# Graph attention and a 30-step feed-forward: x1 is formed on VectorE, statistics of two tiles are joined, maxima are kept negated

## What was changed

- VectorE forms x1 with two passes with a constant and two SBUF operands: xres + min(exp(att), 1), then + max(att, 0). The result is x1 + 1; the surplus 1 is taken out of the feed-forward's constant (`c_less_1`), and the statistics are not moved by it but for the mean, which is used with it. POOL's two additions, VectorE's pass over `neg` and ScalarE's relu go. The passes run at lag 8, where POOL's second addition ran.
- The maxima are kept negated: scores are negated under the mask, the minimum is taken, the leaky relu is a minimum, and the exponential has scale -1. The separate negation goes.
- One bn_stats over the two tiles of a graph, read interleaved, gives the mean and the sum of squares of each; the four bn_aggr of a graph go. The scales that this moves are put into `eps_t`, `gain_t` and `gw`.
- The edge flag is multiplied in the attended product, and the separate product `rnorm` goes.
- SyncE waits for the statistics of x1 and no longer for the aggregation. Setup has two more small VectorE steps, and a tile `spare` that nothing uses is declared ahead of `x1_sb`.

```diff
--- before.py
+++ after.py
@@ -36,7 +36,7 @@
 BATCHES = ROWS // (P * UT * UNITS)
 SLOTS = BATCHES * STEPS * UNITS
 
-SETUP_STEPS = 4 + 5 + 4 * CB + 4
+SETUP_STEPS = 4 + 6 + 1 + 4 * CB + 4
 
 
 DT = 3
@@ -106,8 +106,7 @@
 
         xin = sb("xin", [P, 2, NB, C])
         xres = sb("xres", [P, 2, NB, C])
-        g_st = sb("g_st", [P, 2, NB, 6])
-        g_mv = sb("g_mv", [P, 2, NB, 2])
+        g_st = sb("g_st", [P, 2, NB, 3])
         g_ve = sb("g_ve", [P, 2, NB])
         g_rstd = sb("g_rstd", [P, 2, NB])
         hn = sb("hn", [P, 2, NB, C])
@@ -115,21 +114,19 @@
         sd = sb("sd", [P, NB, 8, 4])
         lr = sb("lr", [16, 2, N], F32R)
         rh = sb("rh", [16, 2, HEADS, N], F32R)
-        mx = sb("mx", [P, 2, HEADS])
-        mxl = sb("mxl", [P, 2, HEADS])
+        neg_mx = sb("neg_mx", [P, 2, HEADS])
         nmx = sb("nmx", [P, 2, HEADS])
         rs = sb("rs", [P, 4, HEADS])
-        rcp = sb("rcp", [P, 2, HEADS])
-        rnorm = sb("rnorm", [P, 4, HEADS])
+        rcp = sb("rcp", [P, 4, HEADS])
         neg = sb("neg", [P, 2, NB, C])
-        x_st = sb("x_st", [P, 2, NB, 6])
-        x_mv2 = sb("x_mv2", [P, 2, NB, 2])
+        x_st = sb("x_st", [P, 2, NB, 3])
         x_ve = sb("x_ve", [P, 2, NB])
         x_rs = sb("x_rs", [P, 2, NB])
 
-        x_mv = sb("x_mv", [P, HALVES, 2])
+        x_mean = sb("x_mean", [P, HALVES])
         x_rstd = sb("x_rstd", [P, HALVES])
 
+        spare = sb("spare", [P, 176])
         x1_sb = sb("x1_sb", [P, 2, UNITS, UF])
         st = sb("st", [P, UNITS, UT, 3])
         ve = sb("ve", [P, UNITS, UT])
@@ -152,6 +149,7 @@
         g_hi = sb("g_hi", [P, GR, UT, CB, P], F32R)
         g_lo = sb("g_lo", [P, GR, UT, CB, P], F32R)
         x_shift = sb("x_shift", [P, HALVES])
+        c_less_1 = sb("c_less_1", [P, C])
         rstd_g = sb("rstd_g", [P, UNITS, UT])
         ps = ctx.enter_context(nc.psum_tensor("ps", [P, 8, 512], F32))
 
...
@@ -264,7 +257,7 @@
                     sp.dma_start(xin[:, r], graph(x, k, g)).then_inc(s_xin[r], 16)
                 if live(0):
                     g, r = j, j % 2
-                    freed(sp, s_xmv, k * GBODY + g - 1)
+                    freed(sp, s_xbn, k * GBODY + g - 1)
                     sp.sem_inc(passed["sp"], 1)
                     freed(sp, s_x1st[r], 16 * (2 * k + g // 2))
                     sp.sem_inc(passed["sp"], 1)
@@ -305,43 +298,30 @@
                                         fill=1.0, base=-HEADS * q, pattern=[[-1, HEADS]],
                                         channel_multiplier=1).then_inc(s_id, 1)
             nc.gpsimd.memset(exponent[:], -0.5).then_inc(s_id, 1)
-            nc.gpsimd.memset(eps_t[:], EPS).then_inc(s_id, 1)
-            nc.gpsimd.memset(gain_t[:], GAIN).then_inc(s_id, 1)
+            nc.gpsimd.memset(eps_t[:], EPS * C).then_inc(s_id, 1)
+            nc.gpsimd.memset(gain_t[:], GAIN * ROOT).then_inc(s_id, 1)
             nc.gpsimd.memset(avg[:], 1.0 / C).then_inc(s_id, 1)
             nc.gpsimd.memset(eps_sum[:], EPS * C).then_inc(s_id, 1)
             pool.wait_ge(s_id, 12)
 
             def slot(k, j, live):
-                if live(8) and j % 2 == 0:
-
-                    g = (j - 8) // 2
-                    r = g % 2
-                    pool.wait_ge(s_el, k * GBODY + g + 1)
-                    nc.gpsimd.tensor_tensor(xres[:, r], xres[:, r], att[:, g % GBODY], ALU.add).then_inc(s_x1, 1)
                 if live(-8) and j % 2 == 0:
 
                     g = (j + 8) // 2
                     r = g % 2
-                    pool.wait_ge(s_gmv, k * GBODY + g + 1)
-                    nc.gpsimd.tensor_tensor(g_ve[:, r], g_mv[:, r, :, 1], eps_t[:, 0:NB],
+                    pool.wait_ge(s_gbn, k * GBODY + g + 1)
+                    nc.gpsimd.tensor_tensor(g_ve[:, r], g_st[:, r, :, 2], eps_t[:, 0:NB],
                                             ALU.add).then_inc(s_gve, 1)
                     pool.wait_ge(s_gve, k * GBODY + g + 1)
                     nc.gpsimd.tensor_tensor(g_rstd[:, r], g_ve[:, r], exponent[:, 0:NB],
                                             ALU.pow).then_inc(s_grs, 1)
-                if live(7) and j % 2 == 1:
-
-                    g = (j - 7) // 2
-                    r = g % 2
-                    pool.wait_ge(s_neg, k * GBODY + g + 1)
-                    pool.wait_ge(s_xres[r], 16 * (2 * k + g // 2 + 1))
-                    nc.gpsimd.tensor_tensor(xres[:, r], xres[:, r], neg[:, r], ALU.add).then_inc(s_el, 1)
                 if live(9) and j % 2 == 1:
 
                     g = (j - 9) // 2
                     r = g % 2
-                    pool.wait_ge(s_xmv, k * GBODY + g + 1)
-                    nc.gpsimd.tensor_copy(x_mv[:, bass.ds(k * HBODY + 2 * g, NB)], x_mv2[:, r]).then_inc(s_xmc, 1)
-                    nc.gpsimd.tensor_tensor(x_ve[:, r], x_mv2[:, r, :, 1], eps_t[:, 0:NB],
+                    pool.wait_ge(s_xbn, k * GBODY + g + 1)
+                    nc.gpsimd.tensor_copy(x_mean[:, bass.ds(k * HBODY + 2 * g, NB)], x_st[:, r, :, 1]).then_inc(s_xmc, 1)
+                    nc.gpsimd.tensor_tensor(x_ve[:, r], x_st[:, r, :, 2], eps_t[:, 0:NB],
                                             ALU.add).then_inc(s_xve, 1)
                     pool.wait_ge(s_xve, k * GBODY + g + 1)
                     nc.gpsimd.tensor_tensor(x_rs[:, r], x_ve[:, r], exponent[:, 0:NB],
@@ -350,7 +330,7 @@
                     nc.gpsimd.tensor_tensor(x_rstd[:, bass.ds(k * HBODY + 2 * g, NB)], x_rs[:, r],
                                             gain_t[:, 0:NB], ALU.mult).then_inc(s_xrg, 1)
 
-            scan_slots(pool, HALVES, HBODY, (-8, 7, 8, 9), slot, peeled=2)
+            scan_slots(pool, HALVES, HBODY, (-8, 9), slot, peeled=2)
 
             def power(k, u, last_step):
 
@@ -379,7 +359,7 @@
 
                         buf, u = with_c
                         t = x1_sb[:, buf, u, j // 2 * C:(j // 2 + 1) * C]
-                        nc.gpsimd.tensor_tensor(t, t, c_sum[:].unsqueeze(1), ALU.add).then_inc(f_c, 1)
+                        nc.gpsimd.tensor_tensor(t, t, c_less_1[:].unsqueeze(1), ALU.add).then_inc(f_c, 1)
 
             for b in range(BATCHES):
                 first = b * STEPS
@@ -558,7 +538,7 @@
                     freed(act, s_rcp, k * HBODY + s - 3)
                     for h in range(HEADS):
                         last = nc.scalar.activation(em[:, s % ER, h], em[:, s % ER, h], ACT.Exp,
-                                                    bias=nmx[:, r, h:h + 1],
+                                                    bias=nmx[:, r, h:h + 1], scale=-1.0,
                                                     accum_out=rs[:, s % 4, h:h + 1])
                     last.then_inc(s_exp, 1)
                 if live(-6) and j % 2 == 0:
@@ -593,8 +573,7 @@
                     r = g % 2
                     act.wait_ge(s_att, k * HBODY + 2 * g + 2)
                     freed(act, s_x1, k * GBODY + g - 1)
-                    nc.scalar.activation(neg[:, r], att[:, g % GBODY], ACT.Exp)
-                    nc.scalar.activation(att[:, g % GBODY], att[:, g % GBODY], ACT.Relu).then_inc(s_ex, 1)
+                    nc.scalar.activation(neg[:, r], att[:, g % GBODY], ACT.Exp).then_inc(s_ex, 1)
 
             scan_slots(act, HALVES, HBODY, (-6, -4, -3, 0, 2, 5), slot, peeled=2)
 
@@ -693,6 +672,9 @@
             n = step(V.tensor_tensor(c_sum[:], ps[:, 2, 0:C], b_bc[:], ALU.add))
             dve.wait_ge(s_set, n)
             step(V.tensor_scalar(c_bc[:], c_sum[:], GAIN, None, ALU.mult))
+            step(V.tensor_scalar(c_less_1[:], c_sum[:], -1.0, None, ALU.add))
+            n = step(V.tensor_scalar(gw[:, :, 0:C], gw[:, :, 0:C], ROOT, None, ALU.mult))
+            dve.wait_ge(s_set, n)
             for k in range(CB):
                 for side in range(2):
                     n = step(V.tensor_tensor(prod[:], gw[:, k, 0:C].rearrange("p (h d) -> p h d", h=HEADS),
@@ -715,35 +697,34 @@
                     s, r = j, j % 2
                     dve.wait_ge(s_e, h0 + s + 1)
                     freed(dve, s_te, h0 + s - ER + 1)
-                    freed(dve, s_mxl, h0 + s - 1)
+                    freed(dve, s_nmx, h0 + s - 1)
                     dve.sem_inc(passed["dve"], 1)
                     for h in range(HEADS):
                         last = V.tensor_tensor_reduce(out=em[:, s % ER, h],
                                                       in0=ps_e[:, h // 2, (h % 2) * N:(h % 2 + 1) * N],
-                                                      in1=mask[:, s % NB], scale=1.0, scalar=-3e38,
-                                                      op0=ALU.add, op1=ALU.max, accum_out=mx[:, r, h:h + 1])
+                                                      in1=mask[:, s % NB], scale=-1.0, scalar=3e38,
+                                                      op0=ALU.add, op1=ALU.min, accum_out=neg_mx[:, r, h:h + 1])
                     last.then_inc(s_ttr, 1)
                 if live(4):
 
                     s = j - 4
                     i, g4 = s % NB, (s // NB) % GBODY
```

(137 more changed lines are left out.)

## The program it belongs to

```python
import jax
import jax.numpy as jnp

def _layernorm(x, axis=-1, eps=1e-5):
    m = jnp.mean(x, axis=axis, keepdims=True)
    v = jnp.var(x, axis=axis, keepdims=True)
    return (x - m) / jnp.sqrt(v + eps)

# x (64, 256, 256); adj (256, 256) int, about 1.6% ones; W (256, 256); a (4, 128)
def _L0_gnn_ref(h, adj, W, a):
    Wh = (h @ W).reshape(h.shape[0], h.shape[1], N_H, D_F)      # N_H 4, D_F 64
    a_src, a_dst = (a[:, :D_F], a[:, D_F:])
    s_src = jnp.einsum('bnhd,hd->bnh', Wh, a_src)
    s_dst = jnp.einsum('bnhd,hd->bnh', Wh, a_dst)
    e = s_src[:, :, None, :] + s_dst[:, None, :, :]
    e = jnp.where(e > 0, e, NEG_SLOPE * e)                      # 0.2
    e = jnp.where((adj != 0)[None, :, :, None], e, -jnp.inf)
    alpha = jnp.nan_to_num(jax.nn.softmax(e, axis=2), nan=0.0)
    h_out = jnp.einsum('bijh,bjhd->bihd', alpha, Wh)
    return jax.nn.elu(h_out.reshape(h.shape[0], h.shape[1], N_H * D_F))

def step(h, _):                                                 # 30 times
    h = h + 0.01 * jnp.tanh(h)
    h = h * jax.nn.sigmoid(h)
    h = layernorm(h, ln_w, ln_b)
    h = jnp.einsum('bsc,dc->bsd', h, W) + b
    return (h, None)

x = x + _L0_gnn_ref(_layernorm(x, axis=-1), adj, L0_gnn_W, L0_gnn_a)
x = x + _L0_ffn_ref(_layernorm(x, axis=-1), ...)                # scan of step
```

## The kernel as it stood

| | |
|---|---|
| time, median of 3 runs | 4477.55 us (4477.11 to 4486.31) |
| profiled execution | 4480.06 us, span 4478.3 us |
| busy share of the span: TensorE, VectorE, ScalarE, POOL | 97%, 96%, 84%, 80% |
| granted TensorE clock, mean | 0.981 |
| POOL additions that form x1, from 100 to 500 us | L337 mean 1271 ns, L320 mean 1426 ns |
| ScalarE relu of the attended product, same stretch | L597 mean 613 ns |
| bn_stats of one tile (128x256), same stretch | L782 413 ns, L791 396 ns |
| negation of the maxima, same stretch | L746 mean 235 ns |

### Its profile

How to read it: one execution, slowest core, us unless ns; L and a number is a source line. 1 busy time by engine, 2 the same in 40 slices (tenths; PEclk the granted TensorE clock), 3 DMA queues, 4 the chain that set the end, 5 groups by cost and what they waited for, 6 DMA issues and landing times.

```text
span 4478.3 us, 106719 instructions
## 1 busy us (share of the span) xinstructions
PE 4338.5 (97%) x36300; PEld 4242.8 (95%) x36300; DVE 4315.8 (96%) x9305; ACT 3758.0 (84%) x5762; POOL 3568.8 (80%) x2592
## 2 busy tenths in 40 slices
PE   7999997999999999999999999999999999999999
PEld 6888886899999999999999999999999999999999
DVE  7999997899999998999999989999999899999999
ACT  6888887888888888888888888888888888888887
POOL 2444444899888888998888889988888799888887
PEclk9999997999999999999999999999999999999999
DMA  2222222100000002000000020000000100000001
GB/s 63 66 68 70 70 70 91 39 0 0 0 0 0 0 0 75 0 0 0 0 0 0 0 75 0 0 0 0 0 0 0 38 0 0 0 0 0 0 0 38
DMA packets 87709, 85.56 MB, mean 19 GB/s; under 512 B 4721, under 2 KB 87537, under 8 KB 87665
## 3 DMA queue, kind: packets, MB, share of 16 engines
q1 hardware_dynamic: 87664, 85.08, 6.0%
HBM read 51.51 MB, written 33.55 MB: 19 GB/s over the span
## 4 chain that ended last, share of the span: by engine, by line
PE 84%; DVE 7%; issue 5%; ACT 3%; DVEq 0%; DMA 0%; POOL 0%; SPq 0%; ACTq 0%; POOLq 0%
PE ps L502 57%; PE ps L520 18%; PE ps L533 3%; DVE x_sb L721 2%; PE ps L449 2%; ACT state L611 1%; PE ps L484 1%; ACT g_hi L625 1%; DVE x_st L782 1%; PE ps L437 1%; DVE x_sb L743 1%; DVE g_st L791 1%; PE ps L426 0%; DVE nmx L746 0%; DVE mxl L741 0%
## 5 line engine op out<-in xcount | busy, mean ns | idle before, releaser
L377 POOL TENSOR_TENSOR state<-state,th 128x1024 f32<-128x1024 f32 x960 | 2290.7, 2408 | 58.2 <-ACT th L648 58.2
L502 PE MATMUL ps<-w_hi,g_hi 128*128 128x256 f32 x7680 | 2217.0, 289 | 0.0
L502 PE MATMUL ps<-w_lo,g_hi 128*128 128x256 f32 x7680 | 2132.2, 278 | 0.0
L502 PE MATMUL ps<-w_hi,g_lo 128*128 128x256 f32 x7680 | 2128.4, 277 | 0.0
L847 DVE SCALAR_TENSOR_TENSOR state<-ps,rstd,c_bc 128x256 f32<-128x256 f32 x3712 | 1539.8, 477 | 52.0 <-PE ps L502 19.5
L625 ACT ACTIVATE g_hi<-ps 128x1024 fp32r<-128x1024 f32 x960 | 988.5, 1030 | 559.4 <-PE ps L520 559.4
L502 PEld LDWEIGHTS ps<-w_lo,g_hi 128*128 128x128 f32 x7680 | 1447.3, 188 | 0.0
L502 PEld LDWEIGHTS ps<-w_hi,g_hi 128*128 128x128 f32 x7680 | 1445.7, 188 | 0.1
L502 PEld LDWEIGHTS ps<-w_hi,g_lo 128*128 128x128 f32 x7680 | 1443.8, 188 | 0.0
L837 DVE BATCH_NORM_STATS2 st<-state 128x6 f32<-128x512 f32 x1920 | 1271.3, 704 | 14.9 <-ACT state L630 14.9
L520 PE MATMUL ps<-ident,state 128*128 128x128 f32 x7680 | 997.3, 273 | 27.4 <-ACT state L630 27.4
(11 more groups left out here) (84 smaller groups left out, 2909.0 us busy)
## 6 DMA issues: line engine op xcount, KB each, us to landing
xin<-in_x SPq DMA_DIRECT2D x64, 256.0 KB, 2.7
xres<-in_x SPq DMA_DIRECT2D x64, 256.0 KB, 2.6
x_scratch<-xres SPq DMA_DIRECT2D x64, 256.0 KB, 2.2
x_sb<-x_scratch SPq DMA_DIRECT2D x32, 512.0 KB, 8.7
out<-x_sb SPq DMA_DIRECT2D x32, 512.0 KB, 2.9
gw<-in_L_gnn_W SPq DMA_DIRECT2D x1, 256.0 KB, 2.8
a_bc<-in_L_gnn_a SPq DMA_DIRECT2D x1, 256.0 KB, 4.1
adj_i<-in_adj SPq DMA_DIRECT2D x1, 256.0 KB, 4.3
```

The costliest lines, as they stand in the source:

```text
L377: nc.gpsimd.tensor_tensor(state[:, j], state[:, j], th[:, j % TR], ALU.add).then_inc(f_u, 1)
L502: last = nc.tensor.matmul(ps[:, q + t // 2, t % 2 * C:(t % 2 + 1) * C], g[:, r, t, c], w[:, c], start=(n == 0), stop=(n == len(parts) - 1))
```

## A guess before measuring

VectorE was taken to bound the attention stage, with TensorE close behind. Of 1.65 us a graph saved, 1.1 would show: 70 us over 64 graphs, plus 1 us setup, so 4477.5 - 70 + 1 = 4408 us, range 4384 to 4442.

## Measured

The edit saved 2.3% of the run time.

The kernel after takes 4372.1 us (median of 4 runs, 4370.5 to 4381.48) against 4477.33 us before: ratio 0.977, 95% interval 0.9758 to 0.9782.

The account below looks back on a forecast made before the run.

Parts of the forecast that it names:

- Step 1: Attention stage: VectorE is the tight engine, 145.75 of 150 us busy, against 139.41 for TensorE and 129.28 for ScalarE.
- Step 2: VectorE in attention: 1.8 us of holds and 1.3 us of work go, 1.45 us is added; net 1.65 us a graph.
- Step 3: TensorE in attention: busy share at clock 0.92 leaves 0.8 us; with a small clock rise a graph takes 10.2 us.
- the cap: Attention stage: TensorE's busy share limits the shown saving to 1.1 us a graph of VectorE's 1.65 us.
- The slower rival: Attention: new passes collide with POOL's small powers, path to next scores 0.2 us a graph beyond saving; 4490 us, slower 0.03.

## Looking back

### Why the prediction was right on VectorE and wrong on the size

The prediction said 70 us faster, 4408 us, with 4442 us as the slow edge of its range and 4384 as the fast one. The kernel took 4372.1 us, 105 us less than the 4477.33 us before. The direction was right; the size was not.

**The main cause.** In the kernel before, POOL's two additions of 128x512 ran at the same time as VectorE instructions that they held up: a leaky relu over 128x1024 took 2.33 us in place of 1.22, and a product over 128x4 took 0.90 us in place of 0.21. The other addition, over that product, is this row of the kernel before, and the product started at 401.81:

```profile
401.41 1.27 POOL L337 TENSOR_TENSOR xres<-xres,neg 128x512 f32<-128x512 f32 x1 [3.47 <-DVE neg L774]
```

In the kernel after, no VectorE instruction is held in that way. This alone is worth 84.6 of the 105 us: the kernel before with nothing removed and only two waits added, so that POOL's additions start after that product, took 4402.74 us against 4487.3 us. With the two additions cut from 512 to 8 elements it took 4399.25 us against 4484.75 us, the same gain. The kernel after with one addition of 128x512 a graph put in took 4430.04 us, some 48 us more by the ratios to the kernel before (0.9878 and 0.977). The remaining 20 us are the operations that left VectorE: with joined statistics, negated maxima and the edge flag in the attended product, but x1 still formed by POOL's two additions, the kernel took 4381.24 us against 4484.75 us, and no leaky relu was held. The stage could get no shorter than TensorE's work: 9.5 us a graph, with TensorE busy 500.00 of 500 us in the kernel after.

The Trainium skill says on its page "SBUF — State Buffer", under "Who interferes with whom", that VectorE and GpSimd share one pair of SBUF ports, that this pair is an exclusive lock, and: "Issue order, not op shape, decides who blocks." The traces agree in most cases: where the leaky relu began 0.10 us first, POOL's addition took 2.25 us in place of 1.27, and where the addition began 0.02 us first, the leaky relu took 2.33 us in place of 1.22. At such small distances the recorded starts do not always tell who pays. In eight graphs of the kernel before the addition is recorded 0.01 to 0.02 us first, and yet the leaky relu keeps its 1.22 us and the addition takes 2.36; VectorE pays one instruction later, as its negation over 128x4 takes 1.24 us in place of 0.16:

```profile
393.37 2.36 POOL L320 TENSOR_TENSOR xres<-xres,state 128x512 f32<-128x512 f32 x1 [0.15 <-issue]
393.38 1.22 DVE L743 SCALAR_TENSOR_TENSOR x_sb<-x_sb 128x1024 f32<-128x1024 f32 x1
...
394.52 1.24 DVE L746 TENSOR_SCALAR nmx<-mxl 128x4 f32<-128x4 f32 x1
```

The same page says that VectorE instructions with at most one SBUF input, outside its two-port modes, do not contend; here the masked maxima (one operand in PSUM) stayed at 0.42 us and bn_stats over 512 elements at 0.67 us beside a running addition.

**Step 1: VectorE was the tight engine in attention. Right.** Two waits that gave VectorE its time back, and left all other work in place, gave 84.6 us.

**Step 2: 1.8 us of holds a graph, net 1.65 us off VectorE. About right as a sum, wrong in what it was put down to.** The trace of the kernel before has the leaky relu held in only 44 of the 64 graphs; in 16 others one of the two 128x4 instructions around it is held instead, for about 1.0 us. The product is held in 60. Together that is 102 us, 1.7 us in each of 60 graphs. A graph went from 11.09 us to 9.50 us over the whole stage, 1.59 us, with VectorE busy 497.17 of 500 us at the end. The prediction gave the 1.8 us to the removal of POOL's additions. But x1 formed on VectorE alone, with the additions gone, brought only 22 us (4462.35 against 4484.75), since its two passes cost 1.31 us a graph, of which the pass over exp(att) that they replace gives back only 0.33, and small gaps on VectorE, covered by the holds until then, came back: 0.39 us from an aggregation to the masked maxima where it had been 0.16. And all the rest of the change, with both POOL additions and the relu kept, took 4381.24 us against 4484.75: a ratio of 0.9768, that of the whole change (0.977). With joined statistics, fewer small operations and no separate product, VectorE reaches its leaky relu 0.32 us before POOL's last small multiplication, so POOL waits, and the addition runs beside bn_stats. The forming of x1 on VectorE added nothing that was measured to the rest of the change; it took some 44 us in 500 of VectorE's slack (453.4 us busy without it, 497.2 with it).

**Step 3: TensorE leaves only 0.8 us, a graph would take 10.2 us. Wrong, and this is the step that put the time outside the range.** The prediction took TensorE's busy share of 93% at a granted clock of 0.92 as nearly a floor, and let the clock rise "a little". It was no floor. The low clock came from the gaps that VectorE's delays left. In the kernel before, TensorE sat idle for 1.46 us at 170 us, and the matmuls behind it ran slow:

```profile
170.37 0.74 PE L437 MATMUL ps<-rh,lr 16*128 16x256 f32 x4 [1.46 <-DVE mx L721]
171.03 3.31 PE L449 MATMUL ps<-state 128*128 128x64 f32 x16
174.13 1.06 PE L473 MATMUL ps<-ident,sd 128*16 128x128 f32 x4
174.98 3.59 PE L484 MATMUL ps<-gw,hnt 128*128 128x264 f32 x8
178.41 1.04 PE L426 MATMUL ps<-ident,x_sb 128*128 128x128 f32 x8
179.37 0.73 PE L437 MATMUL ps<-rh,lr 16*128 16x256 f32 x4
180.03 2.00 PE L449 MATMUL ps<-state 128*128 128x64 f32 x16
```
```profile
171.00:179.00 8.00, 8.00 (x35) 0.57 0.15 46
```

The sixteen matmuls of L449 take 3.31 us there and 2.00 us at full clock; the eight of L484 take 3.59 us, and 1.95 us at full clock. From 171 to 179 us the granted clock was 0.57, most of it at the lower of the two levels, 1.2 of 2.4 GHz. Between 50 and 640 us the kernel before has 22 such idle times of TensorE of over 1 us, not all of them with slow matmuls behind them. With the waits alone added, and not one matmul changed, it has none, and the clock from 100 to 600 us went from 0.91 to 1.00; in the kernel after there is none either and the clock is 1.00 as well. With x1 alone formed on VectorE there are 28, and the clock is 0.95. At full clock TensorE needs 9.5 us a graph: two kernels whose VectorE is busy 453 and 497 us of 500 have the same 9.48 and 9.50 us, both with TensorE at 500.00. ScalarE is near full in the first (499.37 us) but has 20 us to spare in the second (479.68), so it does not set the 9.5 us. That this is TensorE's floor is read from these traces; no run took work from TensorE to try it. The Trainium skill, page "TensorE: Matmul & The Clock Gate", section "Part 1: The HAM clock gate (the "warmup" mystery)", has the throttled state as the default that activity releases; the rise from 0.91 to 1.00 with the gaps gone agrees with it.

Had the prediction let the whole of its 1.65 us a graph through, 64 graphs would have given 105.6 us and 4373 us, within 1 us of what was measured. So the failed term was the cap: 1.1 us a graph where the stage gave 1.59. That the uncapped sum comes so close is in part luck. TensorE's 9.5 us a graph would have stopped a larger saving at the same 1.6 us, and the kernel without the forming of x1 on VectorE, with 44 us less on VectorE in 500, is not faster.

**The slower rival** (the two new passes colliding with POOL's small powers, 4490 us) did not come: those passes took 0.66 and 0.69 us in the mean, and POOL was only waiting when they ran.

What stays open: which of negated maxima, joined statistics and the edge flag in the attended product does most of their joint gain, and what exactly ends the small gaps of VectorE around the aggregations.

### What to carry to other kernels

When a VectorE instruction has two durations in one trace (here 1.22 and 2.33 us, 0.21 and 0.90 us), look at what GpSimd started at that time; the cure may be one more wait that moves the GpSimd instruction beside VectorE work that it does not hold, before any work is moved. A TensorE busy share taken at a lowered granted clock is not a floor if its idle time is put down to the engine that is about to be relieved: take its durations from a stretch at full clock. And one part of a change measured alone may hide that another part brings the whole gain already.

### What the runs showed of the hardware that was not expected

- The hold goes both ways, and small differences of the start decide it: the addition took 2.25 us in place of 1.27 when the leaky relu was 0.10 us ahead of it; with the addition recorded 0.01 to 0.02 us ahead it went either way; a POOL multiplication over 128x2 took 0.95 us in place of 0.20 under a leaky relu that was 0.32 us ahead.
- Tiny instructions are held as well: a product over 128x4 took 0.90 us in place of 0.21 and ended, at 402.71, with the addition that had begun 0.40 us before it (402.68). A negation over 128x4 took 1.24 us in place of 0.16.
- Masked maxima with one operand in PSUM (0.42 us beside an addition and without) and bn_stats over 512 elements (0.67 us beside an addition, 0.70 without) were not held.
- A hold cost less than its length where a small gap lay behind it: 0.35 us of added stream was followed by a gap 0.24 us shorter.
